# Joining the slices and the last stage of an audio tower in one block, with the last stage's first two batches projected in the slices' last rounds

**Profile.** The page is one execution under the profiler, slowest core; times in us unless marked ns, Lnnn a source line. Parts: engine busy times, 40 slices in busy tenths (PEclk is TensorE's granted clock), DMA queues, the critical chain, the costliest instruction groups (busy, mean ns, idle before and its releaser), DMA issues. The chain is left out here.

```text
span 3407.9 us, 81191 instructions
## 1 busy us (share of the span) xinstructions
PE 3063.6 (90%) x24976; PEld 2182.4 (64%) x24976; DVE 2626.5 (77%) x7757; ACT 1815.3 (53%) x4488; POOL 1298.5 (38%) x1365
## 2 busy tenths in 40 slices
PE   0799999999999799998999974999999999999995
PEld 0588888888788644445777752666666666666663
DVE  4788888888888578875888854688778778877883
ACT  0255555555555455554766631466556555555652
POOL 1443444434344144440000003355455445444532
PEclk9899999999999899996888865899999999989995
DMA  4100000000000000000000003335333444333420
GB/s 140 34 22 22 14 21 14 21 21 14 21 14 8 1 1 0 0 0 1 1 0 0 0 0 54 56 68 76 60 59 68 65 66 64 59 59 59 74 43 4
DMA packets 74286, 111.03 MB, mean 33 GB/s; under 512 B 20104, under 2 KB 65480, under 8 KB 73576
## 3 DMA queue, kind: packets, MB, share of 16 engines
q1 hardware_dynamic: 72936, 106.85, 16.8%
q10 hardware_dynamic: 1024, 0.39, 0.0%
HBM read 76.01 MB, written 30.82 MB: 31 GB/s over the span
## 5 line engine op out<-in xcount | busy, mean ns | idle before, releaser
L2698 DVE TENSOR_REDUCE qe_top<-psum 125x1 f32<-125x375 f32 (+2 forms) x896 | 500.2, 596 | 212.5 <-PE psum L2232 210.2
L2508 ACT ACTIVATE qe_E<-psum 125x375 f32<-125x375 f32 (+1 forms) x896 | 457.0, 531 | 262.9 <-PE psum L2232 244.9
L2232 PE MATMUL psum<-bconst 125*125 125x125 bf16 (+2 forms) x1792 | 482.2, 269 | 0.0
L624 PE MATMUL psum<-Q,K 96*125 96x125 f32 (+3 forms) x2304 | 405.0, 312 | 0.5 <-ACT E L835 0.4
L2243 PE MATMUL psum<-qe_K,qe_Q 96*125 96x375 bf16 (+2 forms) x1536 | 323.8, 294 | 58.0 <-DMA qe_K<-query_key_parts 28.8
L624 PEld LDWEIGHTS psum<-Q,K 96*125 96x125 f32 (+1 forms) x2304 | 334.9, 189 | 24.4 <-issue 1.2
L1174 POOL TENSOR_TENSOR Q<-rot 64x375 f32<-64x375 f32 (+1 forms) x256 | 305.8, 1214 | 73.4 <-DVE rot L975 61.4
L2255 PE MATMUL psum<-qe_Q,qe_K 97*125 97x375 bf16 (+2 forms) x1536 | 329.5, 294 | 2.2 <-ACT qe_E L2508 1.7
L835 ACT ACTIVATE E<-psum 125x500 f32<-125x500 f32 x384 | 226.2, 589 | 171.2 <-PE psum L644 168.0
L2243 PEld LDWEIGHTS psum<-qe_K,qe_Q 96*125 96x125 bf16 x1536 | 177.9, 144 | 162.1 <-DVE qe_top L2698 76.0
L2232 PEld LDWEIGHTS psum<-bconst 125*125 125x125 bf16 x1792 | 260.2, 145 | 9.7 <-issue 6.6
(11 more groups left out here) (354 smaller groups left out, 7213.2 us busy)
## 6 DMA issues: line engine op xcount, KB each, us to landing
qe_Q<-query_key_parts SPq DMA_DIRECT2D x192, 187.5 KB, 6.1
query_key_parts<-qe_parts SPq DMA_DIRECT2D x32, 843.8 KB, 3.6
s_row<-scores SPq DMA_DIRECT2D x32, 366.2 KB
qe_K<-query_key_parts SPq DMA_DIRECT2D x192, 46.9 KB, 6.6
x_tokens<-x SPq DMA_DIRECT2D x32, 187.5 KB
x_chunks<-x SPq DMA_DIRECT2D x4, 750.0 KB
E<-x SPq DMA_DIRECT2D x4, 750.0 KB
out<-qe_hout SPq DMA_DIRECT2D x32, 93.8 KB
```

The lines of the kernel that those rows point to most:

```text
L624: nc.tensor.matmul(out[:, first * TP:(first + n) * TP].rearrange("p (o q) -> p o q", o=n), t.K[0:rows(h), par, h, jt * TP:(jt + 1) * TP], ...
L2232: return nc.tensor.matmul(out, B("ident_b")[0:TP, 0:TP], rhs, start=False, stop=True, skip_group_check=True)
L2508: nc.scalar.activation(E[:, e % 2, a:a + width], bank[0:TP, 4 + n % 2, 0:width], ACT.Exp).then_inc(e_done, 1)
L2698: nc.vector.tensor_reduce(dst, src, AX, ALU.max).then_inc(m_read, 1)
```

**Old kernel.**

| | us |
|---|---|
| median of 3 timed runs | 3450.6 |
| lowest and highest | 3449.06, 3461.65 |
| the profiled execution | 3409.64 |
| its span, from the first to the last instruction | 3407.9 |
| PE busy in the span | 3063.6 (90%) |
| DVE busy | 2626.5 (77%) |
| ACT busy | 1815.3 (53%) |
| POOL busy | 1298.5 (38%) |

**Reference program.**

```python
h = _L0_tok_ref(x, score_proj)                    # keep the best 375 tokens
h = h + _L0_attn_ref(_layernorm(h), ...)          # attention with relative positions
h = h + _L0_ffn_ref(_layernorm(h), ...)           # 8 experts, top 2
h = h + _L1_attn_ref(_layernorm(h), ...)          # "slices": attention over 64 slice tokens per head
h = h + _L1_ffn_ref(_layernorm(h), ...)           # "query experts": the last stage
```

```python
sx = einsum('bsh,ndh->bnsd', x, hl_w) + hl_b      # 4 heads of 16
pad = sx == 0
q = einsum('bnsd,neod->bneso', sx, wq)            # 4 query experts per head
k, v = ...                                        # one key, one value per head
scores = einsum('bnesd,bntd->bnest', q, k) * d**0.5 + causal
qkv = where(pad, 0, softmax(scores) @ v)
...                                               # gates, two layer norms, two small layers
resid = sx[arange(nh), arange(nh)]                # head n of BATCH n, n = 0 to 3
hn = layernorm(mixed + resid, ln_g, ln_b)
```

**Change tried.**

`slices` and `query_experts` now share one block; `first_heads` as a stage is gone. `slices` no longer opens a block but returns four functions, one per engine, which are called at the start of `query_experts`' functions with a few of its steps in hand (`q`). The order on each engine is then: the set-up of both, the slices with steps of batches 0 and 1 of the last stage put between their own in the rounds after the last batch has entered, and then the last stage from its round 2 on (`first=2`).

- PE: rounds 32, 33 and 34 get `turn_input`, three `project`, `project_values` and `project_plain` of batch 0, and `turn_input` and three `project` of batch 1. They write banks 2, 3, 4 (batch 0) and 3, 4, 5 (batch 1), and bank 0, instead of bank 1. After the slices PE waits for the last addition (`added`).
- ACT, DVE and POOL get the steps that go with them. `xT` of the last stage has a second buffer, for batch 1.
- First heads: `first_heads(b)` takes the `xT` that the last stage makes anyway, batches 0 and 1 at the start of round 2, batch 2 in round 3, batch 3 in round 4, through bank 3; DVE's `keep_heads` copies them.
- Set-up: WH is folded before the slices start; POOL clears the buffers and fills K's row in rounds 1 to 4 of the slices (`clear`); DVE copies the tables at the end of round 5 (`copy_tables`), after which `set_up` is raised.
- SBUF: the two stages' buffers are laid out so that some of the last stage's share their space with those of the slices. In `rounds`, `tail=2` keeps DVE's rounds 30 and 31 out of the loop.

```diff
-def rounds(eng, step, lags, tally, n, period=2):
+def rounds(eng, step, lags, tally, n, period=2, first=0, tail=0):
...
@@ slices, tensor: step(r)
+                after = lambda n: isinstance(r, int) and r == nb + n
                 if three:
                     attend(b3)
+                if after(1):
+                    q.project(0, 0, 2)
+                if after(2):
+                    q.project(1, 1, 1)
...
                 if three:
                     spread(b3, 1 - par)
+                if after(1):
+                    q.project_values(0, 0)
+                if after(2):
+                    q.project(1, 1, 2)
...
                 if two:
                     project(b2)
+                if after(1):
+                    q.project_plain(0, 0)
...
                 if two:
                     scores(b2)
+                if after(1):
+                    q.turn_input(1, 1)
                 if one_:
                     turn_sums(b1)
+                if after(0):
+                    pe.wait_ge(t_kept, nb)
+                    pe.wait_ge(e_done, nb * NT)
+                    q.turn_input(0, 0)
...
                     gather_slices(b1, 1 - par, 0)
+                if after(0):
+                    q.project(0, 0, 0)
...
                     gather_slices(b1, 1 - par, 1)
+                if after(0):
+                    q.project(0, 0, 1)
+                if after(1):
+                    q.project(1, 1, 0)
             rounds(pe, step, LAGS, own_x[0], nb)
+            pe.wait_ge(added, nb)
@@ slices, scalar: step(r)
+                if after(1):
+                    q.first_part(0, 0, 1)
+                    q.whole(0, 0, 1)
                 if two:
                     keep_weights(b2, par, 3)
+                if after(1):
+                    q.first_part(0, 0, 2)
+                    q.whole(0, 0, 2)
...
+            for i in range(3):
+                q.first_part(1, 1, i)
+                q.whole(1, 1, i)
@@ slices, vector: set-up, step(r)
+            q.keep_folded()
             nc.vector.memset(norm.carry[:], 0.0).then_inc(set_up, 1)
...
                     attended(b3)
+                if after(0):
+                    q.apply_norm(0, 0)
                 if one_:
                     sum_up(b1, 1 - par)
...
                     own_keys(b2)
+                if after(0):
+                    q.start_norm(1, 1)
+                if after(1):
+                    q.apply_norm(1, 1)
                 if one_:
                     widen(b1)
...
+                if isinstance(r, int) and r == 5:
+                    q.copy_tables()
+                if after(-1):
+                    q.start_norm(0, 0)
+                if after(1):
+                    q.not_zero(0, 0)
@@ slices, gpsimd
+                if isinstance(r, int) and 1 <= r < 5:
+                    pool.wait_ge(norm.root, r + 1)
+                    q.clear(r - 1)
             rounds(pool, step, LAGS, own_x[2], nb)
+            q.take_norm_root(0, 0)
+            for i in range(3):
+                q.leave_rest(0, 0, i)
+                q.other_parts(0, 0, i)
+                if i == 1:
+                    q.take_norm_root(1, 1)
+            q.leave_rest(1, 1, 0)
@@ query_experts
+        P_BANKS = {0: (2, 3, 4), 1: (3, 4, 5)}
+        heads_in = lambda r: ((0, 1), (2,), (3,))[r - 2] if isinstance(r, int) and 2 <= r < 5 else ()
+            def first_heads(b):
+                if b == 0:
+                    pe.wait_ge(full_done, NP + 1)
+                if b >= 2:
+                    pe.wait_ge(heads_read, b)
...
+            slices_on[0](pe, EarlyTensor(fold, turn_input, project, project_values, project_plain))
+            rounds(pe, step, LAGS, own_x[0], nb, 3, first=2)
```

More of the change, by code:

```diff
@@ L284, in rounds @@
     tally.base, tally.n = entry + count * per, 0
-    for t in range(n, n + lags):
+    for t in range(n - tail, n + lags):
         step(t, t % period)
@@ L2955, in step @@
                     leave_rest(bs[0], s[0], 0)
-            rounds(pool, step, LAGS, own, nb, 3)
+            slices_on[3](pool, EarlyGpsimd(clear, take_norm_root, leave_rest, other_parts))
+            rounds(pool, step, LAGS, own, nb, 3, first=2)
+        with nc.Block() as block:
+            block.sync(sync)
+            block.tensor(tensor)
+            block.scalar(scalar)
+            block.vector(vector)
+            block.gpsimd(gpsimd)
 def flat3(ap):
```

285 lines of the change are left out of this document (160 added, 125 removed).

**Outcome.** New time over old: 0.9874, so faster.

The changed kernel takes 3395.9 us, the median of 4 runs (3390.4 to 3410.8); before, timed beside it, 3449.8 (3422.3 to 3461.7): ratio 0.9874, 95% interval 0.9832 to 0.9915. Two later timings on other chips gave 0.9853 (0.9812 to 0.9893) and 0.9849 (0.9821 to 0.9877). So it is faster by 1.3 to 1.5%, 43 to 52 us, where 61 us (ratio 0.9823) and a range of 3374 to 3405 had been predicted. The ratio is not that of the two medians, which differ by 54 us and whose ratio is 0.9844: the median of the changed kernel's own runs lies inside the predicted range, and 0.9874 of the 3450.6 us from which the prediction started is 3407.1, just over it.

The account below looks back on a forecast made before the run. It took the 78.2 us chain between two full stages as the bound. The first score was to move from 2099.5 to 2038.5, gain 61.0 us: 3389.6 us timed, own range 3382 to 3397, with A, B and C 3374 to 3404.

Parts of the forecast that it names:

- The start set-up, +2.5 us: At the slices: DVE's WH work before they start adds 1.5 us, its table copies in round 5 add 1.0.
- the term taken at nothing: GpSimd's clears in the slices' early rounds fit its 12.8 us idle before each norm root; cost 0.
- Path (a): Slices' last rounds: batch 0's stack through DRAM, store issued at 2020.0, loads landing 17.9 us later at 2037.9.
- Path (b): TensorE's own order through the slices' tail: ends at 2033.1, plus 2.5 and heads' 2.9, first score at 2038.5.
- The second stack 12.4 us after the first score: Last stage: batch 1 stays covered with some 6 us slack, so its stack starts 12.4 us after the first score.
- Rival A: Slices' tail: the clock comes back, inserted work falls to 8.8 us; gain 73 us, 3378 us; chance 0.17.
- B: Slices' tail: inserted pieces also cost their handovers, 8 to 10 us more; gain 52, 3399 us; chance 0.13.
- C: Last stage: the saving is given back at the second stack, late by 11 us; gain near 50, 3401 us; chance 0.05.
- D: Slices take a worse clock, 8.4 us more a round; over 12 rounds 40 us slower, 3490 us; chance 0.03.
- E: The change does not reach the gap, the work staying behind the slices' end; no change; chance 0.02.
- A shorter gap should shift the rest as a whole: From first score to the end of the span: same loop order, so still 1308 us, only earlier.

Follow-up runs that it names:

- 44 more: Changed kernel plus 44 do-nothing TensorE instructions ahead of batch 1's first scores, profiled and timed twice; ratios to before 0.9833 and 0.9801.
- 88 more: Changed kernel plus 88 do-nothing TensorE instructions, spread over the waits ahead of the scores of batches 1, 2 and 3; ratio to before 0.9815.
- 22 more: Changed kernel plus 22 do-nothing TensorE instructions ahead of batch 1's first scores; ratio to before 0.9882.
- both of 1621 instructions: Changed kernel, last stage's TensorE loop cut from 2061 instructions by leaving out 36 of 48 weighing products and covered waits: 3378.5 us with 44 added instructions, 3310.0 without.
- the last experiment: Changed kernel with the last stage's first two batches projected behind the slices' last round, not inside it; 3412.0 us, 0.9951 of before.
- the written-out kernels: Before and changed, each with TensorE's last-stage rounds issued from Python, not a hardware loop: 3372.1 us (0.9825 of before) and 3310.2 us (0.9632).
- the shifted kernels: Do-nothing TensorE instructions moving the last loop: changed with 22, 44 or 88 (ratios 0.9801 to 0.9882), before with 212 (1.0089).

**Why the prediction was right or wrong.**

The forecast's sum was right to 8 us and its premise about the rest was not.

*The start set-up, +2.5 us: -3.2 in this execution, and its sign is open.* The set-up did take longer, as worked out from the earlier trace rows, and GpSimd's clear of the K row took 3.84 us inside its idle time, so the term taken at nothing held. From the slices' start to the last jump of their loop there are 437.6 to 437.7 us in the three profiles of the change and the first with 44 more, against 440.9 and 440.7 in two of before (444.9 in the third). But of eight more profiles with the slices as changed up to there, only two are like these (437.2 with 88 more, 437.6 in the second with 44). The other six take 440.4 to 460.6 us: 22 more, both of 1621 instructions, the last stage written out on TensorE and on all engines, and the last experiment. So the clock at the slices' start moves this term by more than the change does. The windows show what the first two profiles differ in. Before, from its slices' start:

```profile
1546.70:1620.00 73.30, 62.43 (x288) 44.00 (x287) 46.02 (x171) 37.25 (x145) 5.20 (x10) 0.63 0.00 1
```

and the change, over the same length: the clock comes up sooner, and more is done (339 matmuls for 288, the fold's 8 among them).

```profile
1549.40:1622.70 73.30, 59.34 (x339) 42.64 (x338) 54.98 (x196) 41.98 (x163) 14.72 (x23) 0.74 0.00 1
```

So -3.2 for +2.5: 5.7 us of the miss, and luck. What raised the clock sooner was not tested.

*Path (a), the stack of batch 0: right, 1.3 us too long.* From that last jump to the store there are 28.6 us, forecast 29.9 (2020.0 less 2.5 less 1987.6). The loads took 17.9 as in the earlier trace rows.

*Path (b), TensorE's order, as the later one: wrong.* It ended at 2032.05, 45.0 us after that jump, where 48.4 were forecast; the inserted projections rather filled waits than lengthened the chain. (a) decided, with 1.46 us of idle time on TensorE. With both, the first score is 484.1 us after the slices' start, not 491.8, and the gap lost 68.7 us, not 61. As it began 2.7 us later in this execution, 66.0 of the span.

*The second stack 12.4 us after the first score: right* (12.6).

*Rival A, the clock in the tail: out.* It stayed at 0.50 from 1991.5 us to the first score. Nor did B, C (the time was given back, but not at the second stack), D or E come.

*"A shorter gap should shift the rest as a whole", 1308 us: this step failed.* The rest took 1355.1 us in the profile beside the forecast, 46.7 more. The step's ground was that the order in the loop is the same, and it is: 2061 instructions, stores after the same ones. What the runs showed in its place: the whole loss hangs on TensorE's hardware loop, for with it written out the two rests are equal (1270.2 and 1273.2). The loop is too large to be kept, so code is fetched in every iteration. What differs is how far the top of the loop lies from a 16 KB boundary of the code, and that no row of the order shows; where the packet falls sets the store (3.5 or up to 5.6 us). That the slow stores, by the wait for K and the clock behind it, make up the difference between the two kernels is argued, not shown: 1334.8 us at the same place, and slow steps without slow stores, speak against it as the whole. The rest also scatters by 28 us in one and the same kernel, and 1308 was the shortest of three. The forecast took one execution's rest for the kernel's. By profiles the change gives back 31 us (means of three each); by the timings, 62 us (the medians of the written-out kernels) or 66 (their ratio, 0.9632/0.9825 = 0.9803) less 43 to 52, so 10 to 23. Both sizes rest on few executions.

*Profile and median.* The prediction took 61 us off the timed median although its profile lay 41 us under it. Some 25 of these 41 us are the short rest of that one profile.

**What to carry to other kernels.**

Before a shorter stage is credited, take more than one profile and compare the parts that should not move; here one part of 1300 us scatters by 28. Look at the "instruction" queues in the part that holds the time: if code moves while a hardware loop runs, the loop is not kept, and its stores and jumps then depend on where other code puts it. Writing it out on the bounding engine alone brought 62 us on before and 70 on the changed kernel, more than the change itself. Making its body small enough should do the same, but was shown only on a kernel that leaves work out.

**What the runs showed of the hardware.**

- TensorE keeps a loop over 7 blocks of 256 instructions (1621 instructions with the top at 144, no packet) and not one over 8 (1621 with the top at 188, 9 packets in each iteration) or over 9 (2061, 10 packets). The Trainium skill (Advanced Engine Details and Errata, "ISA Cache") gives 128 KB for TensorE and 16 KB for 256 instructions, by which 8 such blocks would be held, an estimate from its figures; the runs put the bound between 7 and 8.
- The jump back of a loop that is not kept came with 2.9 to 3.8 us of idle time at places 144 to 188 and 6.1 to 6.6 at 232. Why 232 is worse was not tested. In loops that are kept TensorE stands for at most 1.9 us in the 6 us behind the jump, and waits there for another engine. The same page's "Control Flow Timing" gives about 108 ns for a compare-and-branch; no run here shows the jump by itself.
- An 844 KB store that a 16 KB code packet meets lasts up to 2.1 us longer (3.5 to 5.6). What makes it longer is not shown.
- A wait on a semaphore that has long been set is not free on TensorE: in the traces of the shifted kernels such an instruction, two waits, starts every 0.11 us, 212 of them in 22.9 us.
